# The square of the decay moved from VectorE to ScalarE in a gated recurrent block with experts

## The chip, the cores and the metric

The kernel runs on one core of a Trainium2 chip. The metric is the device time of one execution in microseconds, the median of several. Engines are named as in the profile: PE is TensorE, DVE VectorE, ACT ScalarE, POOL GpSimd, SP SyncE.

## The reference, cut to what matters

```python
xn = layernorm(x)                                  # x: (4, 1024, 128)
h = rmsnorm(xn, ln1_w)
x_in = h @ w_in.T
gate = sigmoid(h @ w_gate.T)
a = sigmoid(a_param + x_in @ w_a.T)                # the decay, 256 channels
state[t] = a[t] * state[t-1] + sqrt(1 - a[t]*a[t] + 1e-8) * x_in[t]
s = xn + (gate * state) @ w_out.T
s = s + (silu(h2 @ Wmg.T) * (h2 @ Wmu.T)) @ Wmd.T  # h2 = rmsnorm(s, ln2_w)
moe = top-2 of 8 experts on xn (width 352), plus a shared expert (width 176)
out = x + s * silu(moe)
```

The term in question is a*a, elementwise, for 256 channels x 4096 tokens.

## The kernel before

The 4096 tokens are 32 tiles of 128; four tiles make a block of 512 tokens, and there are eight blocks, 0 to 7. Every engine has its own program, written out by hand in order, and the engines wait for one another by counting semaphores. There is no scheduler: an instruction that waits holds back all that stands behind it on its engine.

The program has these stages. In the opening the inputs are normalised, the weights are turned and split into high and low parts, the router's logits are made, and the recurrence of block 0 is run. Then comes `run_block(0)`, into which VectorE's routing is laced (`choose_second`, `place`, `find_slots`, `find_experts`). When the slots are known, GpSimd sends 64 scatters that sort the tokens by expert; beside them blocks 1 to 4 run in a loop. Then come 71 tiles of expert work, and at the end blocks 5, 6 and 7, the gating and the stores.

`run_block(b)` works on two blocks at once: on the projection, the shared expert and the MLP of block b, and on the recurrence of block b + 1. What a block does around the change, with the line of the profile:

- TensorE: projection of y (L631), three pairs of recurrent products (L558 to L560), the transposes of x (L638), the shared expert's products, the MLP's down product of the block before (L702, 8 matmuls, then the transposes of h2, L655, then 24 more), then the MLP's up products (again L558 to L560), which wait for the low part of h2 (L1219) and for ScalarE's gate (L935), and between them the shared down product (L664), which waits for VectorE's `make_s` (L1238).
- ScalarE: four squares of s with their sums (`mid_squares`, L944), the high part of x (L953), `rec_decay` (two Tanh, L925), `rec_x_in` (copy of x_in out of PSUM, L931), `mid_root` (root of the four sums, L949), `rec_root` (L939), SiLU (L967), the high part of h2 (L998), `rec_gate` (Tanh, L935), more SiLUs. Roots need another table of functions than Tanh and SiLU, so a table load stands before L949 and one before the first L967.
- VectorE: `x_lo` (L1151), `make_decay` (decay = 0.5 t + 0.5, L1170), `make_square` (L1174), `make_rest` (1 - square, L1178), `make_h2` (1/rms L1211 and four products L1214), `make_feed` (root times x_in, L1183), the scans (L1190), and so on.

`square`, `rest` and `root` are names of one buffer, `t_decay`, which the profile calls rec_room, as it does x_in and t_gate. In the opening ScalarE runs `rec_x_in(0)` between copies of the experts' weights (`up_weight_hi`, L894) and of x's transposes (`take_x`, L883), for which TensorE's router products (L602) wait. GpSimd makes the low parts of weights by eleven subtractions (L476, L484, L471) while VectorE is in `place` and behind it.

Of the kernel before, what the change touches and what calls it, by code (L numbers as in the profile page):

```python
# [8 lines left out]
ALU = mybir.AluOpType  # L9
ACT = mybir.ActivationFunctionType  # L10
# [5 lines left out]
def gated_recurrent_moe_kernel(  # L16
# [65 lines left out]
    with ExitStack() as ctx:  # L82

        def sb(name, shape, dt=F32):
            return ctx.enter_context(nc.sbuf_tensor(name, shape, dt))

        def sem(name):
            return ctx.enter_context(nc.semaphore(name))
# [73 lines left out]
        decay = sb("decay", [P, RC, BLK])  # L162
        state = sb("state", [P, RC, BLK])

        square = rest = root = t_decay
# [148 lines left out]
        decay_done = sem("decay_done")  # L314
        square_done = sem("square_done")
# [546 lines left out]
        def _(act):  # L862
# [58 lines left out]
            def rec_decay(b, q):  # L921

                act.wait_ge(pair_done, q + 1)
                for c in range(RC):
                    last = act.activation(t_decay[:, c, :], pair[0][:, c, :], ACT.Tanh, bias=ap_half[:, c : c + 1],  # L925
                                          scale=0.5)
                last.then_inc(t_decay_done, 1)

            def rec_x_in(q):
                act.wait_ge(pair_done, q + 2)  # L930
                act.activation(x_in[:, :, :], pair[1][:, :, :], ACT.Copy).then_inc(x_in_done, 1)  # L931

            def rec_gate(q):
                act.wait_ge(pair_done, q + 3)
                act.activation(t_gate[:, :, :], pair[2][:, :, :], ACT.Tanh, scale=0.5).then_inc(t_gate_done, 1)  # L935
# [5 lines left out]
            def mid_squares(b):  # L941
                act.wait_ge(mid_done, b + 1)
                for k in range(BT):
                    act.activation(squares[:, k, :], s_tok[:, b * BT + k, :], ACT.Square,  # L944
                                   accum_out=ssq[:, k : k + 1]).then_inc(ssq_done, 1)

            def mid_root(b):
                act.wait_ge(ssq_done, b * BT + BT)
                act.activation(rms2[:, :], ssq[:, :], ACT.Sqrt, bias=tiny[:, 1:2], scale=1.0 / H).then_inc(rms2_done, 1)  # L949

            def block_x_hi(b):
                act.wait_ge(xT_done, b + 1)
                act.activation(part_hi[:, :], turned[:, :], ACT.Copy).then_inc(xT_hi_done, 1)  # L953
# [27 lines left out]
            def run_block(b, ahead=2, first=0, finals=()):  # L981
                q = b * PAIRS + 3
                mid_squares(b)
                block_x_hi(b)
                if ahead:
                    rec_decay(b + 1, q)
                if ahead:
                    rec_x_in(q)
                if first:
                    experts_gap()  # L990
                mid_root(b)
                if ahead:
                    rec_root(b + 1)
                for n in range(SC):
                    take_silu(b, n, q + 3 * min(ahead, 1) + n)
                    if n == 0:
                        act.wait_ge(h2T_done, b + 1)
                        act.activation(h2_hi[:, :], turned[:, :], ACT.Copy).then_inc(h2_hi_done, 1)  # L998
                        if ahead:
                            rec_gate(q)  # L1000
                for f in finals:
                    silu_final(f)
                if not ahead:
                    take_shared(b)
                    silu_final(NB - 3)
                    silu_final(NB - 2)
                for n in range(SC, SC + IC):
                    take_silu(b, n, q + 3 * min(ahead, 1) + n)
                    if n == SC + 1:
                        if ahead:  # L1010
                            take_shared(b)
                        if ahead > 1:
                            h_hi(b + 2)
# [5 lines left out]
            for b in range(2, NB):  # L1019
                if b > 3:  # L1020
                    take_x(b)
                if b == 3:
                    rec_x_in(0)
                if b < 6:
                    up_weight_hi(b - 2)
                if b == 6:
                    rec_root(0)
# [18 lines left out]
            def experts_gap():  # L1046
                act.wait_ge(gap_done, 1)
                act.activation(egap[:, :], gap[:, :], ACT.Exp).then_inc(egap_done, 1)
# [56 lines left out]
        def _(dve):  # L1105
# [62 lines left out]
            def make_decay(b):  # L1168
                dve.wait_ge(t_decay_done, b + 1)
                dve.tensor_scalar(decay[:, :, :], t_decay[:, :, :], 0.5, 0.5, ALU.mult, ALU.add).then_inc(decay_done, 1)  # L1170

            def make_square(b):
                dve.wait_ge(decay_done, b + 1)
                dve.tensor_tensor(square[:, :, :], decay[:, :, :], decay[:, :, :], ALU.mult).then_inc(square_done, 1)  # L1174

            def make_rest(b):
                dve.wait_ge(square_done, b + 1)
# [147 lines left out]
            def run_block(b, ahead=2, before=1, steps=None, early_gates=(), late_gates=(), state_free=None):  # L1325

                dve.tensor_copy(h_tok[:, :, :], xn[:, bass.ds(b * BT, BT), 0:P]).then_inc(x_tok_done, 1)
                if steps:  # L1330
                    steps[0]()
                middle(b)
                if steps:
                    steps[1]()
                for f in early_gates:
                    gate(f)
                x_lo(b)
                if ahead:
                    make_decay(b + 1)
                    make_square(b + 1)  # L1340
                if ahead:
                    make_rest(b + 1)
                make_h2(b)
                if steps:
                    steps[2]()
                if ahead:
                    make_feed(b + 1)
                shared_act(b, 0)
                make_h2_lo(b)
                if state_free:  # L1350
                    state_free()
                if ahead:
                    scan(b + 1)
                shared_act(b, 1)
                if before:
                    make_s(b - 1)
                if ahead > 1:
                    make_h(b + 2)
                for f in late_gates:
                    gate(f)  # L1360
                if steps:
                    steps[3]()
                mlp_product(b, 0)
                if ahead:
                    make_y(b + 1)
                mlp_product(b, 1)
                if ahead > 1:
                    h_lo(b + 2)
                for j in range(2, IC):
                    mlp_product(b, j)  # L1370
# [28 lines left out]
                h_scales(n)  # L1399
            normalise(6)  # L1400
            make_decay(0)
            make_square(0)
            normalise(7)
            make_h(1)
            make_rest(0)
# [102 lines left out]
```

## Time and profile before

| | us |
|---|---|
| median of 3 runs | 406.24 |
| lowest, highest | 404.88, 410.2 |
| the profiled execution's own time | 407.86 |
| its span, first to last instruction | 406.1 |

| engine | busy us | share of the span | instructions |
|---|---|---|---|
| PE | 356.7 | 88% | 2278 |
| DVE | 264.0 | 65% | 607 |
| ACT | 219.7 | 54% | 470 |
| POOL | 205.4 | 51% | 197 |

The rows below come from one profiled execution, whose time is 1.62 us above the median. A busy share is a mean over the whole span; the stages have different limits, so it does not tell by itself what an instruction costs.

### The profile page before, as it was taken

Reading aid. Unit: us, or ns where it says so; the run is one execution under the profiler, and the core shown is the slowest. Engines: PE = TensorE matmul, PEld = TensorE weight load, DVE = VectorE, ACT = ScalarE, POOL = GpSimd, SP = SyncE. Lnnn points to the kernel's source line nnn. Section 1 sums busy time; section 2 is a strip of 40 time slices with the busy share of each in tenths; the row PEclk is TensorE's granted clock in tenths of the full one; section 3 lists DMA queues with packets and bytes.
Section 4 is the critical chain, followed back from the end, with each engine's and each line's share of the span. In section 5 each row is a group of like instructions: output and inputs, shape, how many; then the busy total and the mean of one; then the engine's idle time right before and its main releaser. Section 6 shows DMA issues by size and latency. Waiting matters only on the chain.

```text
span 406.1 us, 7620 instructions
## 1 busy us (share of the span) xinstructions
PE 356.7 (88%) x2278; PEld 323.0 (80%) x2279; DVE 264.0 (65%) x607; ACT 219.7 (54%) x470; POOL 205.4 (51%) x197
## 2 busy tenths in 40 slices
PE   1699844499999999989999999999999989999792
PEld 1588633388887878769999999999999977887682
DVE  5986799967868696945555454555545439688432
ACT  2569643249394756545555555555555557584530
POOL 6100079677778787804444444444444449222531
PEclk9966585599999999999999999999999999999968
DMA  8999900021111111121222222222222109955957
GB/s 220 323 312 216 194 6 0 15 79 48 40 46 39 51 34 46 46 59 47 65 70 65 59 60 64 65 65 65 60 59 64 46 26 151 135 78 80 152 83 129
DMA packets 53460, 35.16 MB, mean 87 GB/s; under 512 B 5280, under 2 KB 51152, under 8 KB 53440
## 3 DMA queue, kind: packets, MB, share of 16 engines
q1 hardware_dynamic: 36976, 19.96, 21.2%
q0 software_dynamic: 16464, 14.95, 18.5%
q8 instruction: 10, 0.16, 0.2%
q14 instruction: 10, 0.08, 0.1%
HBM read 19.16 MB, written 15.74 MB: 86 GB/s over the span
## 4 chain that ended last, share of the span: by engine, by line
PE 50%; POOL 19%; DVE 15%; issue 6%; ACT 5%; DMA 3%; SPq 1%; DVEq 0%; ACTq 0%
POOL slots L493 18%; PE pair L822 12%; PE pair L813 6%; PE pair L805 6%; PE pair L806 5%; PE pair L807 5%; PE turned L787 2%; PE bytok L631 2%; PE bytok L702 2%; PE bytok L664 2%; PE pair L558 2%; PE pair L560 1%; PE pair L559 1%; DVE h_tok L1214 1%; DVE xn L1145 1%
## 5 line engine op out<-in xcount | busy, mean ns | idle before, releaser
L514 POOL DMA_INDIRECT moved<-state,room x71 | 68.0, 958 | 89.5 <-DVE state L1434 89.5
L493 POOL DMA_INDIRECT slots<-xn,slot_i x64 | 76.1, 1190 | 22.3 <-issue 18.6
L1426 DVE TENSOR_TENSOR act_e<-rec_room,pair 128x352 f32<-128x352 f32 x71 | 37.1, 522 | 44.8 <-ACT rec_room L1063 44.8
L822 PE MATMUL pair<-wd_sb,rec_room 128*128 x426 | 59.0, 274 | 0.7 <-ACT rec_room L1067 0.7
L822 PEld LDWEIGHTS pair<-wd_sb,rec_room 128*128 128x128 f32 x426 | 56.1, 191 | 0.9 <-issue 0.9
L1067 ACT ACTIVATE rec_room<-pair 128x384 f32<-128x384 f32 x71 | 34.9, 491 | 37.7 <-PE pair L813 37.7
L805 PE MATMUL pair<-up_hi,part_hi 128*128 x142 | 51.9, 366 | 0.0
L967 ACT ACTIVATE act_room<-pair 128x512 f32<-128x512 f32 (+1 forms) x48 | 28.7, 597 | 40.6 <-PE pair L560 40.4
L1063 ACT ACTIVATE rec_room<-pair 128x352 f32<-128x352 f32 x71 | 33.0, 464 | 31.7 <-PE pair L807 30.9
L807 PE MATMUL pair<-up_hi,part_lo 128*128 x142 | 45.5, 321 | 0.0
L806 PE MATMUL pair<-up_lo,part_hi 128*128 x142 | 45.5, 321 | 0.0
L1419 DVE TENSOR_TENSOR part_lo<-turned,part_hi 128x128 fp32r<-128x128 f32 x71 | 20.7, 292 | 27.6 <-issue 14.3
L558 PE MATMUL pair<-h_hi,w_hi 128*128 128x512 f32 x64 | 28.6, 446 | 8.1 <-DVE h_lo L1219 6.6
L813 PE MATMUL pair<-ident,act_e 128*128 128x128 f32 x213 | 34.9, 273 | 0.1
L524 POOL DMA_DIRECT2D results<-moved x16 | 21.8, 2040 | 24.6 <-ACT results L978 9.2
L476 POOL TENSOR_TENSOR up_lo<-results,up_hi 128x704 fp32r<-128x704 f32 x8 | 14.1, 1789 | 38.9 <-DMA slots<-up_lo 38.9
L1232 DVE TENSOR_TENSOR act_room<-act_room,pair 128x512 f32<-128x512 f32 x32 | 21.8, 682 | 15.1 <-ACT act_room L967 15.1
L702 PE MATMUL bytok<-wdown_t,act_room 128*128 128x128 f32 x256 | 30.9, 275 | 0.2 <-DVE results L1206 0.2
L702 PEld LDWEIGHTS bytok<-wdown_t,act_room 128*128 128x128 f32 x256 | 30.2, 192 | 1.0 <-DVE results L1206 0.4
L1434 DVE TENSOR_SCALAR state<-pair,room 128x128 f32<-128x128 f32 x71 | 24.5, 345 | 3.7 <-PE pair L822 3.7
L560 PE MATMUL pair<-h_lo,w_hi 128*128 128x512 f32 x64 | 26.9, 421 | 0.0
L806 PEld LDWEIGHTS pair<-up_lo,part_hi 128*128 128x128 f32 x142 | 26.9, 190 | 0.0
(168 smaller groups left out, 804.4 us busy)
## 6 DMA issues: line engine op xcount, KB each, us to landing
room<-slots SPq DMA_DIRECT2D x71, 65.0 KB, 1.9
slots<-up_lo SPq DMA_DIRECT2D x8, 520.0 KB, 10.5
results<-moved POOLq DMA_DIRECT2D x16, 256.0 KB, 6.4
room<-in_L_attn_x_dram SPq DMA_DIRECT2D x4, 512.0 KB, 4.7
out_dram<-results SPq DMA_DIRECT2D x8, 256.0 KB, 3.2
results<-in_L_attn_x_dram POOLq DMA_DIRECT2D x7, 256.0 KB, 5.3
results<-in_L_ffn_Wg_dram SPq DMA_DIRECT2D x1, 1408.0 KB, 8.1
results<-in_L_ffn_Wu_dram SPq DMA_DIRECT2D x1, 1408.0 KB, 11.3
```

Source lines behind the costliest of these rows:

```text
L493: pool.indirect_dma_start(slots, bass.IndirectOffsetOnAxis(ap=slot_i[:, c, t : t + 1], axis=0), xn[:, t, 0:ROW], None).then_inc(scattered[ ...
L514: pool.indirect_dma_start(moved, bass.IndirectOffsetOnAxis(ap=x_tile[:, t % RING, P : P + 1].bitcast(I32), axis=0), y_tile[:, t % 4, :], N ...
L558: pe.matmul(dst, c_hi, m_hi, start=True, stop=False)
L702: last = pe.matmul(bytok[:, k * P : (k + 1) * P], mlp_act[:, j, k * P : (k + 1) * P], wdown_t[:, j, :], start=(j == 0 and k == 0), stop=(j ...
L805: pe.matmul(dst, xe_hi[:, j % 2, :], hi, start=True, stop=False)
L806: pe.matmul(dst, xe_hi[:, j % 2, :], lo, start=False, stop=False)
L807: last = pe.matmul(dst, xe_lo[:, j % 2, :], hi, start=False, stop=True)
L813: last = pe.transpose(pair[2][:, 0, c * P : (c + 1) * P], act_e[:, j % 2, c * P : (c + 1) * P], ident[:, :])
L822: last = pe.matmul(pair[2][:, 1, 0:P], actT[:, j % 2, c * P : (c + 1) * P], wd_flat[:, bass.ds(e * (EC * P) + c * P, P)], start=(c == 0), ...
L1063: act.activation(silu_e[:, j % 2, :], pair[j % 2][:, 0, 0:I], ACT.Silu).then_inc(e_silu_done, 1)
L1067: act.activation(actT[:, j % 2, :], pair[2][:, 0, 0 : EC * P], ACT.Copy).then_inc(e_copy_done, 1)
L1426: dve.tensor_tensor(act_e[:, j % 2, 0:I], silu_e[:, j % 2, :], pair[j % 2][:, 1, 0:I], ALU.mult).then_inc(e_act_done, 1)
```

## The change

The square of the decay is made by ScalarE, with the function Square, from VectorE's `decay`. It stands right behind the copy of x_in, in the opening (block 0) and in each `run_block` that has a block ahead. VectorE's `make_square` is gone; `make_rest` still waits for `square_done`, which ScalarE now counts up.

```diff
+            def rec_square(b):
+                act.wait_ge(decay_done, b + 1)
+                act.activation(square[:, :, :], decay[:, :, :], ACT.Square).then_inc(square_done, 1)
+
...
                 if ahead:
                     rec_x_in(q)
+                    rec_square(b + 1)
                 if first:
                     experts_gap()
                 mid_root(b)
...
                 if b == 3:
                     rec_x_in(0)
+                    rec_square(0)
...
-            def make_square(b):
-                dve.wait_ge(decay_done, b + 1)
-                dve.tensor_tensor(square[:, :, :], decay[:, :, :], decay[:, :, :], ALU.mult).then_inc(square_done, 1)
...
                 if ahead:
                     make_decay(b + 1)
-                    make_square(b + 1)
...
             make_decay(0)
-            make_square(0)
             normalise(7)
```

Lines behind the new function are four higher on ScalarE in the changed kernel: L935 is the new square, L943 the root, L939 the gate, L953 the small root, L971 SiLU.

ScalarE in block 6, from the squares of s to the gate, before:

```order
L944 ACTIVATE h_tok,ssq<-results 128x128 x4
L953 ACTIVATE part_hi<-turned 128x512
L925 ACTIVATE rec_room<-pair,ap_half 128x512 x2
L931 ACTIVATE rec_room<-pair 128x1024
L949 ACT_TABLE_LOAD
L949 ACTIVATE rms<-ssq,tiny 128x4
L939 ACTIVATE rec_room<-rec_room,tiny 128x1024
L967 ACT_TABLE_LOAD
L967 ACTIVATE act_room<-pair 128x512
L998 ACTIVATE h_hi<-turned 128x512
L935 ACTIVATE rec_room<-pair 128x1024
```

The same place in the changed kernel:

```order
L948 ACTIVATE h_tok,ssq<-results 128x128 x4
L957 ACTIVATE part_hi<-turned 128x512
L925 ACTIVATE rec_room<-pair,ap_half 128x512 x2
L931 ACTIVATE rec_room<-pair 128x1024
L935 ACTIVATE rec_room<-decay 128x1024
L953 ACT_TABLE_LOAD
L953 ACTIVATE rms<-ssq,tiny 128x4
L943 ACTIVATE rec_room<-rec_room,tiny 128x1024
L971 ACT_TABLE_LOAD
L971 ACTIVATE act_room<-pair 128x512
L1003 ACTIVATE h_hi<-turned 128x512
L939 ACTIVATE rec_room<-pair 128x1024
```

One instruction has come in between the copy of x_in and the table load, and no table load with it. The same holds for blocks 0 to 5.

ScalarE in the opening, from x_in of block 0 on, before:

```order
L931 ACTIVATE rec_room<-pair 128x1024
L894 ACTIVATE up_hi<-results 128x704
L883 ACTIVATE results<-bytok 128x512
L894 ACTIVATE up_hi<-results 128x704
L883 ACTIVATE results<-pair 128x512
```

And in the changed kernel:

```order
L931 ACTIVATE rec_room<-pair 128x1024
L935 ACTIVATE rec_room<-decay 128x1024
L894 ACTIVATE up_hi<-results 128x704
L883 ACTIVATE results<-bytok 128x512
L894 ACTIVATE up_hi<-results 128x704
L883 ACTIVATE results<-pair 128x512
```

The square stands ahead of the copies of x's transposes for which TensorE's router products wait.

VectorE in block 0, from the end of `place` on, before:

```order
L1295 SCALAR_TENSOR_TENSOR room<-room 128x256
L1151 TENSOR_TENSOR part_lo<-turned,part_hi 128x512
L1170 TENSOR_SCALAR decay<-rec_room 128x1024
L1174 TENSOR_TENSOR rec_room<-decay 128x1024
L1178 TENSOR_SCALAR rec_room<-rec_room 128x1024
L1211 RECIPROCAL r<-rms 128x4
```

And in the changed kernel:

```order
L1297 SCALAR_TENSOR_TENSOR room<-room 128x256
L1157 TENSOR_TENSOR part_lo<-turned,part_hi 128x512
L1176 TENSOR_SCALAR decay<-rec_room 128x1024
L1180 TENSOR_SCALAR rec_room<-rec_room 128x1024
L1213 RECIPROCAL r<-rms 128x4
```

The square is gone between decay and rest, and nothing else has moved there.

## Rows read from the trace of the kernel before

**Rows 1.** The page's chain of work that ended last, by engine.

```profile
PE 50%; POOL 19%; DVE 15%; issue 6%; ACT 5%; DMA 3%; SPq 1%; DVEq 0%; ACTq 0%
```

**Rows 2.** One block's stretch: its us, busy us of PE, PEld, DVE, ACT, POOL, clock.

```profile
110.80:132.90 22.10, 21.33 (x129) 18.15 (x129) 16.74 (x30) 13.92 (x26) 17.73 (x17) 1.00 0.13 42
```

**Rows 3.** ScalarE's groups of instructions: count, busy us and mean ns, idle before.

```profile
L939 ACT ACTIVATE rec_room<-rec_room,tiny 128x1024 f32<-128x1024 f32 x8 | 9.2, 1149 | 7.8 <-DVE rec_room L1178 7.8
...
L931 ACT ACTIVATE rec_room<-pair 128x1024 f32<-128x1024 f32 x8 | 8.2, 1028 | 0.0
```

**Rows 4.** Timeline of block 2: start, duration (us), instruction, [idle before it <-releaser].

```profile
114.01 1.25 ACT L925 ACTIVATE rec_room<-pair,ap_half 128x512 f32<-128x512 f32 x2
...
115.15 1.02 ACT L931 ACTIVATE rec_room<-pair 128x1024 f32<-128x1024 f32 x1
...
116.01 1.22 DVE L1174 TENSOR_TENSOR rec_room<-decay 128x1024 f32<-128x1024 f32 x1
...
117.48 0.30 ACT L949 ACTIVATE rms<-ssq,tiny 128x4 f32<-128x4 f32 x1
...
118.00 1.15 ACT L939 ACTIVATE rec_room<-rec_room,tiny 128x1024 f32<-128x1024 f32 x1 [0.22 <-DVE rec_room L1178]
118.08 0.88 DVE L1214 TENSOR_SCALAR h_tok<-results,r 128x128 f32 x4
...
119.02 0.66 PE L655 MATMUL turned<-ident,h_tok 128*128 128x128 f32 x4
...
119.51 2.84 PE L702 MATMUL bytok<-wdown_t,act_room 128*128 128x128 f32 x24
...
121.43 1.03 ACT L935 ACTIVATE rec_room<-pair 128x1024 f32<-128x1024 f32 x1
...
122.60 0.47 PE L558 MATMUL pair<-h_hi,w_hi 128*128 128x512 f32 x1 [0.25 <-ACT rec_room L935]
...
126.06 1.13 PE L664 MATMUL bytok<-sd_sb,act_room 128*128 128x128 f32 x8 [0.42 <-DVE results L1238]
```

**Rows 5.** Timeline of the opening.

```profile
29.11 1.02 ACT L931 ACTIVATE rec_room<-pair 128x1024 f32<-128x1024 f32 x1
...
31.35 1.06 PE L602 MATMUL pair<-raw_router,results 128*128 128x8 f32 x8 [0.86 <-ACT results L883]
...
36.20 1.23 DVE L1183 TENSOR_TENSOR rec_room<-rec_room 128x1024 f32<-128x1024 f32 x1 [3.25 <-ACT rec_room L939]
```

**Rows 6.** Timeline of block 0: GpSimd's subtractions, VectorE beside them, the first scatter.

```profile
52.86 0.18 DVE L1293 TENSOR_SCALAR room<-tiles_from 128x8 f32<-128x8 f32 x1
...
52.99 7.47 POOL L476 TENSOR_TENSOR up_lo<-results,up_hi 128x704 fp32r<-128x704 f32 x4 [38.86 <-DMA slots<-up_lo]
...
58.97 2.57 DVE L1174 TENSOR_TENSOR rec_room<-decay 128x1024 f32<-128x1024 f32 x1
...
63.06 5.59 DVE L1214 TENSOR_SCALAR h_tok<-results,r 128x128 f32<-128x128 f32 x4
...
65.24 6.59 POOL L476 TENSOR_TENSOR up_lo<-results,up_hi 128x704 fp32r<-128x704 f32 x4
...
74.96 1.91 POOL L493 DMA_INDIRECT slots<-xn,slot_i  x1 [3.12 <-DVE slot_i L1305]
```

**Rows 7.** Timeline of the hand-over from block 4 to the experts.

```profile
177.05 0.30 PE L787 MATMUL turned<-ident,room 128*128 128x128 f32 x1 [1.17 <-DMA room<-slots]
...
177.70 0.29 DVE L1419 TENSOR_TENSOR part_lo<-turned,part_hi 128x128 fp32r<-128x128 f32 x1 [0.46 <-ACT part_hi L1057]
```

**Rows 8.** Timeline of blocks 5 and 6: the root.

```profile
336.98 1.15 ACT L939 ACTIVATE rec_room<-rec_room,tiny 128x1024 f32<-128x1024 f32 x1 [0.59 <-DVE rec_room L1178]
...
358.92 1.15 ACT L939 ACTIVATE rec_room<-rec_room,tiny 128x1024 f32<-128x1024 f32 x1 [0.29 <-DVE rec_room L1178]
```

**Rows 9.** A stretch of block 7: TensorE's busy us and count, granted clock.

```profile
385.60:392.30 6.70, 6.70 (x19) 0.52 0.51 93
```

**Rows 10.** The page's granted TensorE clock in 40 equal slices of the span, in tenths.

```profile
PEclk9966585599999999999999999999999999999968
```

## The prediction

> **What bounds the kernel now.** I read the chain that ended last first. Half of it is TensorE, a fifth GpSimd, and ScalarE has 5% [rows 1]. So three stretches follow one another, and a different thing sets the end of each. Until 74.96 us it is a mixed chain that makes the slot numbers. Then it is the 64 scatters on GpSimd, with blocks 1 to 4 running beside them. From 177 on it is TensorE: the experts, then blocks 5 to 7. The table of stages [rows 2] says how full the engines are: in a block of 22.1 us TensorE is busy 21.33, VectorE 16.74, ScalarE 13.93. Neither helper is full, so the busy shares don't decide. What decides is the order in which TensorE's few short waits end, and these stand in the timeline of one block.
>
> Take block 2 [rows 4]. ScalarE runs x_in (115.15), a table load, the small root of ssq (117.48), waits 0.22 us for `rest`, then root (118.00), table load, SiLU, the copy to h2_hi, and the gate (121.43). Except for that 0.22 it doesn't stop. Its gate ends at 122.46, and TensorE, which was done with its 24 L702 matmuls at 122.35, waits for it until 122.60. So ScalarE's own queue from x_in to the gate is the longest path to the MLP's matmuls, and VectorE's square (116.01 to 117.23) lies beside the first table load. That is the place into which the change puts one more ScalarE instruction.
>
> **The price of the new instruction.** It is 128x1024 f32 from SBUF to SBUF. Two rows of ScalarE have that many elements [rows 3]: the copy x_in 1.03 us (out of PSUM, no bias tile) and the root 1.15 us (SBUF, with a bias tile). The square has no bias tile, so I take the copy's 1.03; consecutive activations overlap by about 0.1 (L925 ends at 115.26, x_in starts at 115.15 [rows 4]). That makes 0.93 on the queue, at most 1.15. A table load would cost far more, but none comes with it: the squares of `mid_squares` (L944) already run in front of Tanh without one, and the instruction rows of the changed kernel (above) have none more. Its wait for `decay` costs nothing in blocks 1 to 6: VectorE has made it by 116.01, where its square starts, and ScalarE's x_in ends at 116.17.
>
> **Blocks 1 to 4.** What leaves VectorE is 1.22 us [rows 4], but `rest` gains little: behind the old square it could start at 117.23, now it waits for one that ends at 116.07 + 1.03 = 117.10. So `rest` stays, and root no longer waits for it: the 0.22 of wait is eaten, and of 0.93 some 0.71 stays on the gate. The other way to TensorE is the small root: it ends at 117.78 now, 118.71 then; 1/rms and h2 start up to 0.9 later, h2's transposes at 119.93 instead of 119.02, the 24 matmuls end at 123.26 against 122.35, while the gate releases TensorE at 122.60 + 0.71 = 123.31. The gate still ends last: 0.71 per block. Behind it all hangs on TensorE and on the scan that follows h_lo, so nothing is given back. Four blocks: 4 x 0.71 = 2.84.
>
> **The opening.** There ScalarE is one unbroken queue: x_in of block 0 (29.11), a copy of Wg/Wu, then the copy of x's transposes (L883), for which TensorE waits until 31.35 [rows 5]. The new square goes ahead of these: 0.93 later. TensorE has no wait behind it up to the gate, and VectorE's feed waits 3.25 us for a root that is in the same queue. So VectorE comes to the routing 0.93 later.
>
> **Block 0, where GpSimd is in the way.** From 52.99 GpSimd runs 11 subtractions back to back until 71.83 [rows 6]. VectorE's instructions there take far longer than elsewhere: the square 2.57 instead of 1.22, four h2 instructions 5.59 instead of 0.88; each waits for about one of GpSimd's. VectorE has 11 such (L1294, the scan, decay, square, rest, four of h2, two of shares()), which is why the slot arithmetic starts only when GpSimd is through: its 3.12 us of wait before the first scatter at 74.96 begins at 71.84. Now the square leaves this stretch (gain: 2.57 less about 1.04 on ScalarE, 1.53). But place()'s small instructions L1289 to L1293 ended at 53.04, as GpSimd began; 0.93 later they fall into it. If each waits for one subtraction of 1.67, there are 15 such instructions and only 11 subtractions: taken in order, one each, decay comes at about 66.0, ScalarE's square, exp, table load and small root follow till 69.0, GpSimd is through at about 71.5, and then two h2 instructions and the three of shares() are left, some 1.2 us with gaps. The slot arithmetic starts at 72.7: +0.9. If they don't wait, the stretch gives -0.4. I take +0.9, since the h2 ones, short as they are, did wait; bounds -0.5 and +1.7 (one more subtraction).
> The Trainium skill, page "SBUF — State Buffer", section "Who interferes with whom", says that a VectorE instruction with two SBUF inputs, or a copy or tensor_scalar in its two-port mode, blocks against GpSimd, that a reduction doesn't, and that ScalarE never waits. By that rule the square would gain its 1.53 and most of the small ones would be held; with neither, block 0 would keep the 0.93. The rows agree for the square and for h2.
>
> **The hand-over to the experts.** TensorE is done with block 4 1.17 us before it can take the first tile at 177.05, VectorE's last product ends at 177.70 - 0.46 = 177.24, and the experts' first VectorE instruction runs at 177.70 [rows 7]. Blocks 1 to 4 come 0.9 + 2.84 = 3.74 later, so VectorE's last product ends at 177.24 + 3.74 = 180.98 and L1419 follows at once: 3.3 later. The slack hides 0.4 to 0.5. The scatters, 0.9 later at most, aren't last any more. The experts have no changed instruction.
>
> **Blocks 5 and 6.** The wait before root was 0.59 and 0.29 there [rows 8], so 0.93 - 0.59 = 0.34 and 0.93 - 0.29 = 0.64 stay. Block 7 makes no next block and has no square.
>
> **Sum:** 3.3 + 0.34 + 0.64 = +4.3 us. The profiled execution took 407.86 (span 406.1 and 1.7 around it), so it would be 412.2; the median of the three runs is 1.6 lower, and I predict from that: 406.24 + 4.3 = 410.5. With the bounds (square 1.15: six blocks and opening 7 x 0.2 = +1.4; block 0 -0.5 or +1.7) the forecast alone reaches from 408.5 to 413.
>
> **Rival 1, VectorE's relief pays.** One of TensorE's waits in a block is put down to VectorE, 0.42 for make_s at L664 [rows 4]. If VectorE's order, not ScalarE's queue, were what ends last, block 0 would start the scatters 1.5 earlier, blocks 5 and 6 would give that and the gate's 0.25 each, 0.67, and blocks 1 to 4 nothing, since the scatters end last behind them: -1.5 - 1.3 = -2.8, 403.4. It decides if root starts no later than now. For it speaks only that VectorE is the busier of the two; against it that ScalarE has 0.22 us to spare before root, not 0.93, and that the opening alone gives 0.93 back.
> The page "Perfetto Trace Analysis" of the Trainium skill, section "Optimizing Scalar/DVE Operations", says that moving work from VectorE to ScalarE can make sense when VectorE is saturated. By it the time would fall to that 403.4. VectorE is busy 16.74 of 22.1, so the trace doesn't bear the condition out. Chance 0.08.
>
> **Rival 2, the clock falls.** TensorE will wait about 1.0 us for h2 in each of blocks 1 to 6 instead of 0.1. The granted clock was half (1.2 GHz) from 385.6 to 392.3, behind a wait of TensorE in block 7 [rows 9]; at 177 it waited 1.17 us [rows 7], and the clock stayed full there and in the experts [rows 10]. The new waits, with the transposes behind them, are of about that length, and there are six. One fall costs half of 6.7 us, 3.4 us; two in six blocks give 410.5 + 6.8 = 417.3. Chance 0.12.
>
> **Rival 3, the knot in block 0.** In its strict queue ScalarE now waits for `decay`, and behind it stand the exp of the routing (for shares()), a table load and the small root. If VectorE reaches decay two subtractions later than I think, all that is 3 later: 413.5. Chance 0.12.
>
> **How the numbers follow.** Forecast 0.68, rivals 0.08, 0.12, 0.12. Range 406 to 415: it holds the forecast with its bounds and rival 3, and leaves out rivals 1 and 2. Two per cent, 8.1 us, is about what a measurement of this kernel tells from no change (its three runs spread over 5.3): within 2% is the forecast, most of rivals 1 and 3, 0.84; slower by more 0.14, rival 2 and the end of 3; faster by more 0.02.
>
> **What would show it.** In the changed profile: a ScalarE instruction 128x1024 of about 1.03 us between x_in and the table load; in blocks 1 to 4 no wait before root, a period of 22.8 instead of 22.1, TensorE's wait for h2 about 1 us, its clock still full; the wait at L602 in the opening 0.93 longer; the first scatter near 75.9; the experts' start near 181; the same experts' time. The prediction is wrong if the square takes 1.3 or more, if a table load comes with it, if the period stays at 22.1 (then something else paced the gate), or if block 0 ends over 2 us from where I put it.

## The result and the profile after

| | before | changed |
|---|---|---|
| median of 12 runs, us | 406.31 | 409.20 |
| lowest, highest | 404.65, 410.2 | 407.87, 412.42 |
| the profiled execution's own time | 407.86 | 409.27 |
| its span | 406.1 | 407.5 |

The ratio is 1.0065, 95% interval 1.0034 to 1.0097: 1.4 to 3.9 us slower, and within 2%. The median of 409.2 lies in the range of 406 to 415 and 1.3 under the 410.5 that was predicted.

The page of the changed kernel, its busy row and its chain by engine. VectorE is busy 10.2 us less than before (264.0), ScalarE 6.8 us more (219.7).

```profile
PE 354.9 (87%) x2278; PEld 321.7 (79%) x2279; DVE 253.8 (62%) x599; ACT 226.5 (56%) x478; POOL 200.0 (49%) x197
...
PE 61%; DVE 16%; ACT 14%; issue 6%; DMA 1%; SPq 1%; DVEq 1%; ACTq 0%
PEclk9966686599999999999999999999999999999987
```

The chain answers to [rows 1]. GpSimd's 19% have gone from it and ScalarE's 5% have become 14%: beside the scatters, the blocks now end last. The clock row answers to [rows 10].

ScalarE's groups, which answer to [rows 3]: count, busy us and mean ns, idle before.

```profile
L943 ACT ACTIVATE rec_room<-rec_room,tiny 128x1024 f32<-128x1024 f32 x8 | 9.1, 1134 | 0.0
L935 ACT ACTIVATE rec_room<-decay 128x1024 f32<-128x1024 f32 x8 | 8.5, 1062 | 6.9 <-DVE decay L1176 6.8
```

A square takes 1.06 us. The root waits for nothing any more (7.8 us before). Of the squares' 6.9 us of waiting for `decay`, 6.8 are those of block 0.

Timeline of block 2 of the changed kernel, which answers to [rows 4].

```profile
116.41 1.02 ACT L931 ACTIVATE rec_room<-pair 128x1024 f32<-128x1024 f32 x1
117.31 1.06 ACT L935 ACTIVATE rec_room<-decay 128x1024 f32<-128x1024 f32 x1
118.39 1.28 ACT L953 ACT_TABLE_LOAD   x1
118.41 0.76 DVE L1180 TENSOR_SCALAR rec_room<-rec_room 128x1024 f32<-128x1024 f32 x1 [1.16 <-ACT rec_room L935]
...
119.69 0.30 ACT L953 ACTIVATE rms<-ssq,tiny 128x4 f32<-128x4 f32 x1
119.89 1.13 ACT L943 ACTIVATE rec_room<-rec_room,tiny 128x1024 f32<-128x1024 f32 x1
120.02 0.18 DVE L1213 RECIPROCAL r<-rms 128x4 f32<-128x4 f32 x1 [0.85 <-ACT rms L953]
...
121.34 0.66 PE L655 MATMUL turned<-ident,h_tok 128*128 128x128 f32 x4 [1.14 <-DVE h_tok L1216]
...
123.31 1.03 ACT L939 ACTIVATE rec_room<-pair 128x1024 f32<-128x1024 f32 x1
...
124.48 0.47 PE L558 MATMUL pair<-h_hi,w_hi 128*128 128x512 f32 x1
```

Three things are to be seen. The queue of ScalarE from x_in to the gate is unbroken now: 116.41 to 123.31, 6.90 us against 6.28 before (115.15 to 121.43 [rows 4]). And the root starts 0.20 behind the small root, which is less than its 0.30 length: the two overlap by 0.1. Before, the root stood behind a wait and had no such overlap. Last, TensorE's first MLP matmul starts at 124.48, 0.14 us behind the end of the gate (123.31 + 1.03 = 124.34); before, it started at 122.60, 0.14 behind 122.46.

The block's stretch, with the columns of [rows 2]: longer by 0.6 us, at a full clock.

```profile
113.50:136.20 22.70, 21.12 (x129) 18.11 (x128) 15.69 (x28) 14.75 (x27) 18.02 (x18) 1.00 0.13 44
```

Milestones of the first profiled execution of each kernel, in us from the span's start:

| | before | changed | later by |
|---|---|---|---|
| TensorE's release at L602 | 31.35 | 32.32 | 0.97 |
| first scatter | 74.96 | 75.53 | 0.57 |
| projection (L631) of block 1 | 87.31 | 87.94 | 0.63 |
| of block 4 | 153.57 | 156.06 | 2.49 |
| VectorE's first expert instruction (L1419) | 177.70 | 180.18 | 2.48 |
| projection of block 5 | 326.88 | 329.36 | 2.48 |
| of block 7 | 372.02 | 375.49 | 3.47 |
| VectorE's last instruction (L1473) | 400.06 | 401.96 | 1.90 |

Up to block 7 the changed kernel is 3.47 us behind, and then it is only 1.90 behind. Nothing of the change is in block 7. The experiments begin with that.

### The profile page after: what moved, and what is told of

Same layout as the page of the kernel before. It is cut to its first block, busy times and chain, and to the rows that moved or that the text cites. A ratio compares the mean times of both kernels' runs of the same rounds, so it can differ in the third digit from the quotient of the medians.

```text
span 407.5 us, 7620 instructions
## 1 busy us (share of the span) xinstructions
PE 354.9 (87%) x2278; PEld 321.7 (79%) x2279; DVE 253.8 (62%) x599; ACT 226.5 (56%) x478; POOL 200.0 (49%) x197
## 4 chain that ended last, share of the span: by engine, by line
PE 61%; DVE 16%; ACT 14%; issue 6%; DMA 1%; SPq 1%; DVEq 1%; ACTq 0%
PE pair L822 12%; PE pair L813 6%; PE pair L805 6%; PE pair L806 5%; PE pair L807 5%; PE bytok L664 4%; PE pair L558 4%; PE pair L560 3%; PE pair L559 3%; PE bytok L631 3%; PE turned L787 2%; DVE state L1192 2%; PE pair L602 2%; PE bytok L702 2%; ACT L953 2%
## 5 line engine op out<-in xcount | busy, mean ns | idle before, releaser
L493 POOL DMA_INDIRECT slots<-xn,slot_i x64 | 73.0, 1141 | 23.2 <-issue 18.6
L971 ACT ACTIVATE act_room<-pair 128x512 f32<-128x512 f32 (+1 forms) x48 | 28.7, 597 | 34.6 <-PE pair L560 34.3
L1419 DVE TENSOR_TENSOR part_lo<-turned,part_hi 128x128 fp32r<-128x128 f32 x71 | 20.7, 291 | 27.3 <-ACT part_hi L1063 18.0
L476 POOL TENSOR_TENSOR up_lo<-results,up_hi 128x704 fp32r<-128x704 f32 x8 | 14.1, 1796 | 39.4 <-DMA slots<-up_lo 39.4
L805 PEld LDWEIGHTS pair<-up_hi,part_hi 128*128 128x128 f32 x142 | 26.8, 189 | 0.0
```

The source lines that it names most:

```text
L493: pool.indirect_dma_start(slots, bass.IndirectOffsetOnAxis(ap=slot_i[:, c, t : t + 1], axis=0), xn[:, t, 0:ROW], None).then_inc(scattered[ ...
L805: pe.matmul(dst, xe_hi[:, j % 2, :], hi, start=True, stop=False)
```

## The experiments

All ratios are against executions of the kernel before taken beside the run, so they are not the quotients of the medians given here. Waits, periods and milestones are from one profile of each run.

**Is the gain in block 7 the change's doing?** Each kernel was profiled two more times, unchanged.

> The changed kernel once more, for a second profile of it. In the first one TensorE's clock was half for 3.4 us in block 7, before the change for 6.8 us, and the time from block 7's projection to the last VectorE instruction was 26.5 us against 28.0. Theory 1 (the stretch varies from one execution to the next, whatever the kernel): it may be 3.4, 6.8 or 10.2 us here, and the time behind the projection 26.5, 28.0 or 29.3 us. Theory 2 (the change shifts the point at which the clock falls): always 3.4 and 26.5. Both expect that everything between the start of block 1 and the projection of block 7, outside the hand-over, repeats within 0.1 us: period 22.70.

> The changed kernel a third time. Theory 1: 3.4, 6.8 or 10.2 us of half clock in block 7, not the same in all three profiles. Theory 2: 3.4 again. The first scatter by theory 1 spreads by about 1 us between the three profiles (the opening's half-clock stretches), by theory 2 it stays within 0.2 of 75.53.

> The kernel before once more, for a second profile of it. Theory 1 (the half-clock stretch of block 7 varies from one execution to the next): 3.4, 6.8 or 10.2 us, with 26.5, 28.0 or 29.3 us from block 7's projection to the last VectorE instruction. Theory 2 (the change sets it): 6.8 and 28.0 again. Period of the blocks 22.08 by both; the first scatter between 73.9 and 76, since the opening's half-clock stretches vary too.

> The kernel before a third time. Theory 1: 3.4, 6.8 or 10.2 us of half clock in block 7, not the same in all three profiles. Theory 2: 6.8 again. The first scatter by theory 1 spreads by about 1 us between the three profiles, by theory 2 it stays within 0.2 of 74.96.

| | before, three profiles | mean | changed, three profiles | mean |
|---|---|---|---|---|
| first scatter | 74.96, 74.92, 73.50 | 74.46 | 75.53, 76.26, 74.69 | 75.49 |
| projection of block 1 | 87.31, 86.65, 86.61 | 86.86 | 87.94, 89.60, 86.94 | 88.16 |
| period of blocks 1 to 4 | 22.09, 22.10, 22.10 | 22.10 | 22.71, 22.71, 22.71 | 22.71 |
| projection of block 7 | 372.02, 371.13, 370.88 | 371.34 | 375.49, 376.89, 374.54 | 375.64 |
| half clock in block 7 | 6.8, 6.8, 10.2 | | 3.4, 6.8, 6.8 | |
| from there to the last VectorE instruction | 28.04, 28.03, 29.34 | 28.47 | 26.47, 27.91, 28.04 | 27.47 |
| time | 407.86, 405.79, 407.34 | 407.00 | 409.27, 411.99, 410.02 | 410.43 |

Windows at half clock in block 7: the first changed profile, the second one, and the third one of the kernel before (columns of [rows 2]).

```profile
389.50:392.90 3.40, 3.40 (x10) 2.60 (x10) 0.69 (x1) 1.84 (x4) 1.28 (x1) 0.57 0.30 86
```

```profile
388.90:395.70 6.80, 6.80 (x24) 5.78 (x25) 0.69 (x1) 1.83 (x4) 1.28 (x1) 0.54 0.32 92
```

```profile
382.40:392.60 10.20, 9.91 (x31) 8.21 (x32) 1.52 (x3) 2.63 (x5) 1.54 (x2) 0.51 0.55 112
```

Theory 1 (the half-clock stretch varies from one execution to the next, whatever the kernel) holds. Behind the same wait of 2.71 us (L664) the clock is at 1.2 GHz for 3.4, 6.8 or 10.2 us, in either kernel, and each step from one length to the next costs 1.3 to 1.6 us. So 1.57 of the first pair's 3.47 came back by the draw of two executions. Over three profiles each, the changed kernel is 4.30 behind at block 7 and 3.43 in its time.
The Trainium skill, page "TensorE: Matmul & The Clock Gate", Part 1 ("The HAM clock gate"), says that the number of matmuls which run cold at a kernel's start varies between runs of the same kernel. The three lengths show such a variation behind a wait late in the kernel too.

**The blocks alone, and the opening alone.** The square is ScalarE's in `run_block` only (first, e2), or in the opening only (second, e1), which is the square for block 0's recurrence.

```diff
 the first, against the changed kernel:
-                    rec_square(0)
+            make_square(0)
 the second, against the changed kernel:
-                    rec_square(b + 1)
+                    make_square(b + 1)
```

> The square is on ScalarE in the seven run_block places, in the opening it is VectorE's, as before. Theory 'ScalarE's queue': period of blocks 1 to 4 22.7, experts' start +1.5, blocks 5 and 6 +0.25 and +0.74, in all about +2.5 us before the end phase; first scatter 0.4 to 1.1 earlier than 74.96, since the small instructions of place() again run ahead of GpSimd and the square has left the stretch. Rival 'the loss is the opening's': the same as before, ratio 1.000, first scatter where it was.

> The square is on ScalarE in the opening only; every other square is VectorE's, as before. Theory 'opening and knot' (the delay of 0.97 us of the opening pushes place()'s small instructions under GpSimd's subtractions, and with VectorE's own square there too the slots come late): the router's wait ends near 32.3, the first scatter comes 1.0 to 1.4 us later than 74.96, the blocks keep their period of 22.08, and as the scatters set the start of the experts, all of it stays: about +1.2 us, ratio 1.003. Rival 'the opening is absorbed' (waits behind it take the 0.97 up): first scatter near 75.0 and no change, ratio 1.000. If the blocks' period moved here, both would be wrong.

The blocks alone: 407.3, ratio 1.006 (1.0009 to 1.0112); period 22.71, so all of the 0.61 per block is there. The first scatter missed what was expected: it came at 77.88, 2.92 later than in the first profile before, and not 0.4 to 1.1 earlier. Most of that is ahead of the change: the opening is that of the kernel before, and yet VectorE came to `place`'s first small instruction (total_i) at 55.32 instead of 51.83, with TensorE's clock lower on the way (PEclk 9755595599 in the first ten slices, against 9966585599). One profile can't say what the change does to the scatters.

The opening alone: 408.16, ratio 1.0067 (1.0023 to 1.0111); period 22.09 as before. The release at L602 came at 32.30, 0.95 later, the first scatter at 76.27, and block 7's projection at 372.77, 1.4 behind the mean of the three profiles before. So the scatter and the ratio came as expected, but not in the way that was expected. None of `place`'s small instructions was caught: they took 0.17 to 0.18 us each, because GpSimd's subtractions began only at 56.34. What was caught in their place was the slot arithmetic, which ran beside the last subtractions: L1305 and the two of L1307 took 1.93, 1.97 and 1.50 us, where the same ones took 0.41, 0.60 and 0.60 before.

The two ratios add up to 1.0127, twice the whole's 1.0065. Their intervals are wide enough for that to be noise, so they show that each part costs something, and not how the cost is shared.

**How does the block's period hang on ScalarE's queue?** Five edits: the changed kernel with another Square activation of 448 elements ahead of each square (e4); with only half of the square on ScalarE (e7, channels 128 to 255 stay VectorE's); and three in which `rest` is gone, because the root computes sqrt(1 - square) by its scale and bias (e5 from the kernel before, e6 from the changed one, and e3, which is e6 with the square behind the small root).

```diff
 e4, in rec_square:
+                act.activation(spare[:, :], decay[:, 0, 0:448], ACT.Square).then_inc(spare_done, 1)
                 act.activation(square[:, :, :], decay[:, :, :], ACT.Square).then_inc(square_done, 1)
 e7: square[:, 0, :] by ScalarE, square[:, 1, :] by VectorE
 e5 (on the kernel before), e6 (on the changed one), in rec_root:
-                act.activation(root[:, :, :], rest[:, :, :], ACT.Sqrt, bias=tiny[:, 2:3])
+                act.activation(root[:, :, :], square[:, :, :], ACT.Sqrt, bias=tiny[:, 2:3], scale=-1.0)
-                    make_rest(b + 1)
 e3: e6, and in run_block
-                    rec_square(b + 1)
                 mid_root(b)
+                    rec_square(b + 1)
```

In e3, e5 and e6 the bias is 1.0 where it was 1e-8, so the reference's 1e-8 under the root is left out.

> The changed kernel with one more activation of 448 elements per partition in front of each square, into a spare tile that nobody reads (about 0.56 us, 0.46 on the queue). Theory 'ScalarE's queue': every block from 1 to 6 grows by that, period 23.15, and the time by about 3 us over the changed kernel's, 411.5 to 412.5. Rival 'only part of the queue is on the path, TensorE's own chain through h2 or VectorE takes over': the period grows by less than half of it. If the clock rival of the prediction is right, the granted clock falls in a block now, since TensorE waits about 1.6 us for h2.

> The square is shared: ScalarE squares the first 128 channels, VectorE the other 128, in every place. ScalarE's queue gets 0.53 us (0.63 less the overlap of 0.1) instead of 0.96. Theory 'ScalarE's queue': period 22.25 to 22.3, between before's 22.08 and the change's 22.70, and the time between the two, about 0.3 to 0.4% above before. Rival 'VectorE's relief would pay if ScalarE got less': period 22.08 or less and a time at or under before's.

> As the run without rest, and the square stands behind the small root instead of in front of its table load. The small root, 1/rms and h2 are then where they were before the change; the gate is not, its queue has the same instructions. Theory 'queue to the gate': the period stays 22.6 to 22.7 and TensorE waits for the gate again, about 0.7 us, instead of about 1.1 for h2. Rival 'through h2' (the late h2 with the 24 matmuls behind it is what costs): the period falls back to 22.1 to 22.2 and the time by some 2 us to about 407.

> The kernel before (square on VectorE) without VectorE's rest: the root is taken of 1 - square directly, by scale -1 and a bias tile of 1.0 (the 1e-8 under the root is left out). Root can then follow the small root at once, 0.3 us earlier. Theory 'ScalarE's queue': period of blocks 1 to 4 21.8 to 21.9 instead of 22.08, hidden behind the scatters; the first scatter one subtraction earlier (73.3 to 74 instead of 74.96), blocks 5 and 6 0.2 to 0.3 each; about 1.6 to 2 us faster than before. Rival 'one VectorE instruction less is worth nothing while ScalarE's queue is the path': same as before within 0.1%.

> The changed kernel without VectorE's rest: the root is taken of 1 - square directly, by scale -1 and a bias tile of 1.0 (the 1e-8 under the root is left out). Theory 'ScalarE's queue': root did not wait for rest in the changed kernel, so blocks keep 22.7; VectorE loses 0.69 us per block to no effect; in block 0 one instruction less meets GpSimd, at most 1 us. Time as the changed kernel's, 408 to 409.5. Rival 'VectorE still counts': the period falls by some tenths.

| | x_in to gate in block 2 | against before | period | against before | median | ratio |
|---|---|---|---|---|---|---|
| e5, before without rest | 5.96 | -0.32 | 21.77 | -0.32 | 402.22 | 0.9922 (0.9889 to 0.9954) |
| before | 6.28 | | 22.09 | | 406.31 | |
| e7, half a square | 6.47 | 0.19 | 22.28 | 0.19 | 406.37 | 1.002 (0.9981 to 1.0059) |
| changed | 6.90 | 0.62 | 22.71 | 0.62 | 409.20 | 1.0065 (1.0034 to 1.0097) |
| e3, behind the small root | 7.04 | 0.76 | 22.86 | 0.77 | 408.49 | 1.0122 (1.0008 to 1.0235) |
| e4, 448 more elements | 7.37 | 1.09 | 23.17 | 1.08 | 413.07 | 1.0179 (1.0108 to 1.0251) |

The first column is the distance between two starts on ScalarE's timeline. The period follows it one for one, over 1.4 us. (The times of e3 and e4 are medians of only four executions, and that of e7 can't be told from the kernel before; the periods carry the argument.) e6 has the changed kernel's period, 22.70, at 407.95 (1.0058, 1.0015 to 1.0101): with the square on ScalarE, `rest` is not on the path.

Block 2 of e5. With no wait for `rest`, the root overlaps the small root, and VectorE's own square, ended at 116.59, is in time for it.

```profile
114.50 1.03 ACT L931 ACTIVATE rec_room<-pair 128x1024 f32<-128x1024 f32 x1
...
115.36 1.23 DVE L1174 TENSOR_TENSOR rec_room<-decay 128x1024 f32<-128x1024 f32 x1
115.54 1.28 ACT L949 ACT_TABLE_LOAD   x1
116.84 0.30 ACT L949 ACTIVATE rms<-ssq,tiny 128x4 f32<-128x4 f32 x1
117.04 1.14 ACT L939 ACTIVATE rec_room<-rec_room,tiny 128x1024 f32<-128x1024 f32 x1
...
120.46 1.03 ACT L935 ACTIVATE rec_room<-pair 128x1024 f32<-128x1024 f32 x1
```

Block 2 of e3. The square stands behind the small root, so h2 is early and TensorE's wait for it is gone; the wait moves to the gate and the block gets longer all the same.

```profile
117.53 0.30 ACT L953 ACTIVATE rms<-ssq,tiny 128x4 f32<-128x4 f32 x1
117.74 1.04 ACT L935 ACTIVATE rec_room<-decay 128x1024 f32<-128x1024 f32 x1
118.81 1.15 ACT L943 ACTIVATE rec_room<-rec_room,tiny 128x1024 f32<-128x1024 f32 x1
...
123.42 0.48 PE L558 MATMUL pair<-h_hi,w_hi 128*128 128x512 f32 x1 [1.00 <-ACT rec_room L939]
```

That is the test of the two paths. In the changed kernel the trace shows TensorE's wait at h2 (1.14 us) and none at the gate, which reads as if the small root were the bound. e3 takes that wait away and gains nothing.

The profiles hold a second test, with no edit at all. There are 84 blocks 1 to 6 in the fourteen profiles of all kernels. In 83 of them the first MLP matmul starts 0.14 or 0.15 us behind the end of the gate (in block 5 of e6 it is 0.31), while from the transposes of h2 to that matmul it is anything from 3.1 to 4.4 us. In the changed kernel's second profile h2 is 0.17 us earlier against the gate than in the first (block 2: TensorE waits 0.96 instead of 1.14 for it), and the period is 22.71 all the same. The gate ends last in every kernel here.

**The opening's order.** The changed kernel, with the square of block 0 put behind the copies of x's transposes, right ahead of its root.

```diff
                 if b == 3:
                     rec_x_in(0)
-                    rec_square(0)
...
                 if b == 6:
+                    rec_square(0)
                     rec_root(0)
```

> The changed kernel with block 0's square, in the opening, moved behind the copies of x's transposes and in front of the root that needs it. The router's wait ends at 31.35 again, the scan of block 0 is still 1 us late. Theory 'opening and knot': routing comes 0.5 to 0.9 earlier than in the changed kernel, the first scatter 0.3 to 1 us earlier, time 0.5 to 1 us under the changed kernel's; the blocks keep 22.70. Rival 'the place of the square in the opening doesn't matter': first scatter and time as in the changed kernel.

It took 409.08, ratio 1.0078 (1.0034 to 1.0121): the gain of 0.5 to 1 us that was expected can't be seen. TensorE's wait for the first copy behind x_in was short (0.19 us at 31.70), but a new one of 1.72 us for a copy stood ahead of its router products at 37.92. From x_in to the root ScalarE took 36.23 - 29.46 = 6.77 us, in the changed kernel 35.91 - 29.13 = 6.78. The first scatter came at 74.39, earlier than in all three profiles of the changed kernel (74.69 to 76.26), and the blocks ran at 22.71. Moving the instruction within the queue moves the wait; the queue stays as long. (Before, it was 34.95 - 29.11 = 5.84.)

## Why the prediction was right, and where its sizes were off

**The square.** Foretold 1.03 us and 0.93 on the queue, with no table load; measured 1.06 and, from end of x_in to end of square, 118.37 - 117.43 = 0.94. Right.

**Blocks 1 to 4.** The mechanism was right: the gate's queue ends last, and the wait before the root is eaten. The term was mis-sized: 0.71 per block, measured 0.61. The sum of the prediction took 0.22 from 0.93. It forgot that an instruction behind a wait has lost the 0.1 of overlap that the prediction itself had used for x_in, and gets it back when the wait goes: 0.94 - 0.22 - 0.10 = 0.62. Four blocks: 2.5 instead of 2.84. e5 shows the same 0.32 from the other side, and again in blocks 5 and 6: without `rest` they are 0.69 and 0.40 shorter, which is the old wait (0.59 and 0.29 [rows 8]) and the 0.1 of overlap that comes back.

**The wait for h2** was foretold at about 1 us: it is 1.14 in block 2, 0.84 and 0.94 in blocks 5 and 6. It came. That the gate would still end last, if only just, was foretold too (123.31 against 123.26), and it did: see the 84 blocks above.

**The opening.** Foretold 0.93, measured 0.97 at L602 in the first profile. That VectorE would then come to the routing 0.93 later was not borne out: it came to `place`'s first small instruction (total_i) 1.50 later in the first pair (53.33 against 51.83) and 2.3 later in the means of three. The profiles don't say how much of that is the change's, for the clock in the opening varies, and with it this point: from 50.35 to 51.83 in three profiles before, 55.32 in e2 with the same opening.

**Block 0.** Foretold +0.9 at the first scatter, with bounds of -0.5 and +1.7. The first profile has +0.57, the means of three +1.03. But the profiles of one kernel lie 1.5 apart, and in kernels with the changed kernel's opening the first scatter came anywhere from 73.26 (e6, which has one instruction less in block 0) to 76.27 (e1). So the size of this term is not shown. The mechanism, small instructions pushed under GpSimd's subtractions, is in the changed kernel's timeline of block 0:

```profile
53.53 0.17 DVE L1291 TENSOR_SCALAR tiles_i<-total_i 128x8 int32<-128x8 int32 x1
53.56 6.64 POOL L476 TENSOR_TENSOR up_lo<-results,up_hi 128x704 fp32r<-128x704 f32 x4 [39.40 <-DMA slots<-up_lo]
53.74 1.54 DVE L1292 CAST tiles<-tiles_i 128x8 f32<-128x8 int32 x1
55.31 1.64 DVE L1293 TENSOR_TENSOR_SCAN tiles_to<-ones,tiles 128x8 f32<-128x8 f32 x1
56.99 1.61 DVE L1294 TENSOR_TENSOR tiles_from<-tiles_to,tiles 128x8 f32<-128x8 f32 x1
58.63 1.60 DVE L1295 TENSOR_SCALAR room<-tiles_from 128x8 f32<-128x8 f32 x1
...
62.99 0.69 DVE L1157 TENSOR_TENSOR part_lo<-turned,part_hi 128x512 fp32r<-128x512 f32 x1
...
71.67 0.17 DVE L1279 TENSOR_SCALAR esum<-egap 128x32 f32<-128x32 f32 x1
```

The last free instruction takes 0.17 us, the next four take 1.54 to 1.64, and after GpSimd is through, at 71.47, it is 0.17 again. This answers to [rows 6], where L1293 was the last small one and still free. How many of the small ones are caught depends on when VectorE gets there: none in the third profile before, one in the second, four in the changed kernel's first, six and five in its second and third. It depends just as much on when GpSimd starts, and this the prediction took as fixed at 52.99. GpSimd waits for a DMA that blanks `slots`; it started at 52.2 to 53.6 in the six profiles of the two kernels, and at 55.1 to 56.3 in all eight of the edited kernels, where no instruction on 8 elements was caught but one in e2. Why its start moved is open.

```profile
51.38 0.17 DVE L1293 TENSOR_SCALAR room<-tiles_from 128x8 f32<-128x8 f32 x1
51.58 0.29 DVE L1294 COPY room<-room 128x248 f32<-128x248 f32 x1
51.91 0.69 DVE L1295 TENSOR_TENSOR_SCAN room<-room 128x256 f32<-128x256 f32 x1
52.19 8.65 POOL L476 TENSOR_TENSOR up_lo<-results,up_hi 128x704 fp32r<-128x704 f32 x4 [38.30 <-DMA slots<-up_lo]
```

Those are of the third profile before; its first scatter came earliest of the six, at 73.50. L1157 above has one of its inputs in PSUM and took its ordinary 0.69 in the middle of the subtractions.
That agrees with the Trainium skill, page "SBUF — State Buffer", section "Who interferes with whom", by which two inputs in SBUF contend with GpSimd's reads, a cast can, and one input in SBUF outside the two-port modes doesn't; it also says that ScalarE never waits, and the square of block 0 took 1.06 as elsewhere.

**The hand-over.** Foretold: 0.4 to 0.5 hidden, experts 3.3 later. In the first profiles 0.6 was hidden (block 4's projection is 2.49 later, its own 0.62 comes on top, and L1419 is 2.48 later). Over three profiles L1419 is at 177.03 before and 180.41 changed: 3.4. The term came out near its size, but by parts that were not: block 1's projection is 1.30 later in the means (0.9 foretold), blocks 1 to 4 add 2.5 and not 2.84, and the slack is no constant. In the three profiles before, TensorE waited 1.17, 1.06 and not at all for the scattered tokens, and from block 4's projection to L1419 it was 24.13, 24.00 and 23.52 us; changed it is 24.12 to 24.14. So 0.6, 0.5 and nothing was hidden. What hid it is the wait for the scatters, [rows 7]; it has given way to a wait for VectorE's product, and GpSimd is off the chain. That wait on the second tile in the changed kernel:

```profile
180.52 0.33 PE L787 MATMUL turned<-ident,room 128*128 128x128 f32 x1 [1.50 <-DVE part_lo L1419]
```

**Blocks 5 and 6.** Foretold 0.34 and 0.64; measured 0.25 and 0.74 in the first pair, 0.24 and 0.67 in the means of three. The first is the same lost overlap (0.94 - 0.59 - 0.10 = 0.25). By that sum block 6 should have had 0.55. There the square waited for `decay`, a wait that the prediction had priced at nothing. Block 6, changed:

```profile
358.71 1.02 ACT L931 ACTIVATE rec_room<-pair 128x1024 f32<-128x1024 f32 x1
358.85 0.93 DVE L1176 TENSOR_SCALAR decay<-rec_room 128x1024 f32<-128x1024 f32 x1 [0.46 <-ACT rec_room L925]
...
359.81 1.06 ACT L935 ACTIVATE rec_room<-decay 128x1024 f32<-128x1024 f32 x1
```

`decay` took 0.93 instead of 0.69 and ended at 359.78. The square started at 359.81; without a wait it would have overlapped x_in by 0.1 and started at 359.63, 0.18 earlier. The second profile shows that case: `decay` took 0.69 there (360.46), the square started at 361.22, 0.10 ahead of the end of x_in, and block 6 was 0.55 longer than in the first profile before (22.09 against 21.54). In the third `decay` took 0.99 and the block 22.33. Why `decay` is slow in some executions is open; in the third profile before it took 0.91.

**The sum.** Foretold +4.3. Over three profiles each, block 7's projection is 4.30 later, but that agreement is partly luck: the term of blocks 1 to 4 was 0.34 too large, and the means of the opening and block 0 rest on profiles that lie 1.5 us apart or more. In the first pair it is 3.47. The median of 12 runs, +2.9 with 1.4 to 3.9, is below 4.3; the three profiled times of each give +3.4. The clock stretches of block 7, drawn anew in each execution, are in that difference, and what part they have in the medians stays open, since only profiles show them. The prediction's own bounds give 409.1 at the lower end (410.5 less 1.4 for block 0) and not the 408.5 that it names; the range of 406 to 415 doesn't hang on it.

**The rivals.** Rival 1 (VectorE's relief pays) is false: the period follows ScalarE's queue, and the root no longer waits at all. It would have needed that very wait to be longer than the square. The condition of the Trainium skill's page "Perfetto Trace Analysis", section "Optimizing Scalar/DVE Operations", that VectorE is saturated, was not met (16.74 busy of 22.1 us), and the time did not fall. Rival 2 (the clock falls in the blocks) did not come: the granted clock is full from 85 us to block 7 in all three profiles of the changed kernel, and e4, with waits of 1.39 to 1.56 us at h2, kept it full in its blocks too. Its price was a little high: 3.4 us for a stretch of 6.7, while in block 7 the step from 3.4 to 10.2 us of half clock cost 2.9. Rival 3 (the knot in block 0) is in part what the second changed profile shows: VectorE reached `decay` at 67.15 there, 1.15 behind the 66.0 that the prediction had worked out, and its first scatter was the latest of the three, at 76.26; in the other two it came at 63.60 and 63.79.

## What to carry to other kernels

Before work goes from a fuller engine to an emptier one, find the queue whose last instruction releases the bottleneck; here the emptier engine held it, and each 0.1 us put into it came out in every block. Count an instruction that now stands behind a wait with the overlap that it loses, and one that no longer does with the overlap that it gets back. The better edit took an instruction out of the chain between decay and root: with `rest` folded into the root's scale and bias, the kernel before took 402.22 us, 0.5 to 1.1% less. That is 1.9 to 4.5 us, where 1.6 to 2 were expected. Its profile shows 1.09 us in blocks 5 and 6 and 1.28 in blocks 1 to 4, part of it behind the scatters; the first scatter, expected earlier than 74, came at 75.11. What made up the rest, if there is one, is open. And where TensorE's clock falls behind a wait, compare milestones ahead of it, or several profiles, not two spans.

## What the runs showed of the hardware that was not expected

- The half-clock stretch behind one and the same wait of 2.71 us lasted 3.4, 6.8 or 10.2 us in executions of the same kernel, which makes 2.9 us between the shortest and the longest (26.47 to 29.34). In the opening the stretches vary as well: 17.1 us from 34.0 in the first profile before, 10.2 us from 39.4 in the second.
- Waits of 0.96 to 1.18 us in every 22.7 us (changed), and up to 1.56 in every 23.2 (e4), left the clock at 2.4 GHz.
- VectorE instructions on 8 elements per partition, 0.17 us long elsewhere, took 1.54 to 1.64 us beside GpSimd's subtractions of 1.66 (6.64 for four) in the changed kernel's first profile: about one VectorE instruction to one of GpSimd's, small as they are. It is no fixed price: in the second and third profiles some took 0.92 to 1.32, and `decay`, with 1024 elements, 0.97 in the first.
- Square had no table load of its own behind Tanh and the copy, nor right behind the small root and ahead of the root (e3).
